# A graph layer's edge passes: degree products as two-column fp32r matmuls, and the short contractions of two helper steps widened to 128 rows

## The chip, the cores and the metric

One core of one Trainium2 chip. The metric is the device time of one execution in microseconds (us). Engines are written as the profile writes them: PE is TensorE's matmul, PEld its weight load, DVE VectorE, ACT ScalarE, POOL GpSimd, SP the queue that issues most DMAs.

## The reference

x is 2500 x 512. There are 80000 edges (src, dst), with one of 8 relations and a weight each; dst is sorted towards small numbers.

```python
# layer 0, then a layer norm
h_self = x @ W_self.T + b_self
H_all  = einsum('rod,nd->rno', W_rel, x) + b_rel[:, None, :]
agg    = segment_sum(H_all[rel, src], dst) + segment_sum(H_all[rel + R, dst], src)
x      = layernorm(x + relu(h_self + agg))        # heads = src and tails = dst, summed both ways
# layer 1: a GCN of two convolutions over the same edges, with self loops
deg    = segment_sum(w, dst) + 1
dinv   = rsqrt(deg)
conv   = dinv[dst] * sum over edges of w * dinv[src] * (x W)[src]
x      = layernorm(x + normalise(conv(relu(conv(x, W1) + b1), W2) + b2))
```

What matters here: the messages of every edge must be summed by node, once for each direction (two passes over all edges); and the degrees, the sum of the edge weights by dst.

## The kernel before

The work has four parts. **First, the table products**: for 16 relation matrices and one self matrix, x times W is made in 128-row tiles as three fp32r products of 512 columns each (high x high, high x low, low x high; lines 1317 to 1319) and written to two tables in HBM, 8 x 2560 rows of 512 in each. DVE adds the biases (line 773). For the first two matrices the bias comes from a small matmul over `bias_r` (line 1321). Beside it GpSimd scatters the edges into order of their node tile (line 514), a counting sort.

**Second, the edge passes** (`edges`, lines 1444 to 1463). The sorted edges lie in CH = 664 chunks of 128 for each pass, so c runs from 0 to 1327. For a chunk GpSimd gathers 128 rows of 512 from the table into a ring of 8 slots (line 547), DVE (in the first pass, `hots`, line 1136) or ACT (second pass, `equal`, lines 630 and 634) makes a 128 x 128 one-hot matrix `onehot` for each of 4 chunks at once, and PE multiplies the one-hot with the gathered rows into a PSUM bank (line 1462); DVE adds each pair of chunks onto its node tile (`add`, line 1168). In the first pass PE also multiplies the same one-hot with the chunk's 128 edge weights, one column (line 1461), into `ps_deg`; ACT copies four such columns at a time into `degpart` (line 606), and `degrees` (line 1123) later sums them by tile. An fp32 product is issued as two weight loads and two matmuls, so lines 1461 and 1462 have 1328 and 2656 matmuls for their 664 and 1328 products.

**What rides in the first pass.** Every engine walks the same loop over c, and each has calls in it by chunk number; constants near line 90 say at which c a step is done. DVE's `second_sort` makes the order for the second pass: 20 comparisons and 5 long scans (c = 2 to 44, line 1053), `starts` (c = 48, lines 861 to 911, some thirty small dependent operations), then for each of the 20 node tiles, every second chunk from c = 54, PE makes positions in two halves of 332 columns (`place_of`, line 1325): a 128-row fp16 product with `notbefore` (line 1330), a 128-row fp16 product with `ones_h` (line 1332), and an fp32 product of ONE row, `ones[0:1]` times offsets of `sm[0:1, 8, t]` broadcast (line 1335). DVE takes them with a predicated copy (line 1064), on which the next tile's products wait. At c = 96 come 40 fp16 products (line 1370), at c = 98 to 117 DVE's 20 reductions over them (line 1073), at c = 120 `codes`, and from c = 124 to 600 `route`: for each column DVE makes three 128 x 128 matrices (lines 932, 933, 935) and PE one fp32 product of 256 columns (line 1379). From c = 600 DVE makes a list of tiles (line 841), from c = STEPS_AT = 640 `step_tables` makes the tables for the third part: small operations on 20 partitions, 20 comparisons of 1024 columns into `begun[0:20]` (lines 989 and 992), and on PE `sums` (line 1392): 20 fp16 products of 512 columns each at c = 649, 652, 656 and 658 with 20 rows of the array (line 1395), and two more at c = 661. ACT copies their results out (line 625).

**Third, the matrix**: in the second pass PE, DVE and ACT also make 1024 blocks of a dense 2560 x 2560 weighted adjacency (lines 1142, 1152, 1472, 630, 634), which SP writes to HBM. **Fourth**, the two convolutions with that matrix (lines 1498 to 1500), small products (lines 1507 and 1513), the norms and the output.

Orders that matter for the change: DVE ends the table products with `first_list` and 7 more evictions and then makes the first one-hots; PE's first edge product waits for these. Waits are on semaphores counted (`s_prod` counts edge products, `s_dcol` ACT's copies of degrees, `s_added` DVE's additions).

## Time and profile before

| | |
|---|---|
| median of 3 runs | 3562.73 us (3560.36 to 3570.93) |
| the profiled execution, its own time | 3564.83 us |
| its span in the profile | 3563.0 us |
| mean granted clock of PE | 0.974 of 2.4 GHz |
| PE busy | 3359.1 us (94%), 14664 matmuls |
| PEld busy | 2300.2 us (65%) |
| DVE busy | 2323.5 us (65%) |
| POOL busy | 1989.9 us (56%) |
| ACT busy | 1104.2 us (31%) |
| DMA | 599.31 MB, mean 168 GB/s |

PE's busy time counts matmuls from their start to a modelled end, so overlapping ones are not counted twice and the time between two starts is the better measure of pace. `PEclk` in a row is the granted clock, 1.00 for 2.4 GHz and 0.50 for 1.2 GHz; between them it is a mean over the stretch. In rows of the timeline `x2` merges two instructions of one line, and the brackets hold the idle time of the engine ahead of it and what ended it. A tile name such as `rings` or `region_k` stands for all that is laid out in that buffer: `onehot` is in `rings`, `gathered` in `region_k`, `w0` in `lists`.

### The profile page before, as it was taken

What the parts mean: (1) busy time and instruction counts of PE and PEld (TensorE: products, weight loads), DVE (VectorE), ACT (ScalarE), POOL (GpSimd) and SP (SyncE); (2) the same over time, 40 slices, a digit from 0 to 9 for tenths busy, and PEclk for the clock granted to TensorE, in tenths of its full rate; (3) what the DMA queues carried; (4) which work ended last, traced back from release to release, by engine and by line L of the source; (5) the groups of instructions that cost most, each with busy time, mean ns of one, the idle gap of its engine ahead of it and who ended that gap; (6) DMA issues with size and microseconds to landing.
All of it is one profiled execution on the core that took longest, in us unless ns stands there. A gap on an engine that the chain in (4) does not pass through costs nothing. (4 is left out here: it accounts for less than half of the span.)

```text
span 3563.0 us, 49277 instructions
## 1 busy us (share of the span) xinstructions
PE 3359.1 (94%) x14664; PEld 2300.2 (65%) x14664; DVE 2323.5 (65%) x6000; ACT 1104.2 (31%) x2648; POOL 1989.9 (56%) x1984
## 2 busy tenths in 40 slices
PE   5999999999989899999999999998999999979998
PEld 4888888888844466666666643454554454459987
DVE  7332232322364698888888863789888888865655
ACT  3200000000000000000000002887999899843444
POOL 0677777777273566666666664765666666610000
PEclk9999999999987999999999998999999999989999
DMA  3333333333243455555555563997999899854553
GB/s 136 126 115 125 115 127 125 116 125 127 86 133 104 142 153 158 158 157 158 158 158 156 159 166 101 277 262 218 265 269 263 258 264 260 253 140 150 177 172 116
DMA packets 350225, 599.31 MB, mean 168 GB/s; under 512 B 62952, under 2 KB 196352, under 8 KB 349452
## 3 DMA queue, kind: packets, MB, share of 16 engines
q0 software_dynamic: 127536, 350.62, 35.2%
q1 hardware_dynamic: 221736, 244.85, 21.0%
q8 instruction: 125, 2.05, 0.2%
q14 instruction: 136, 1.11, 0.1%
q10 hardware_dynamic: 692, 0.68, 0.1%
HBM read 436.64 MB, written 159.29 MB: 167 GB/s over the span
## 5 line engine op out<-in xcount | busy, mean ns | idle before, releaser
L547 POOL DMA_INDIRECT region_k<-table,lists x1328 | 1341.2, 1010 | 862.6 <-PE ps L1462 699.9
L1462 PE MATMUL ps<-region_k,rings 128*128 128x512 f32 x2656 | 1445.2, 631 | 8.1 <-DMA region_k<-table,lists 4.8
L514 POOL DMA_INDIRECT sorted<-region_k,rings x625 | 626.3, 1002 | 283.1 <-issue 190.0
L1472 PEld LDWEIGHTS ps<-rings,region_k 128*128 128x128 f32 x2048 | 302.7, 192 | 446.1 <-issue 418.0
L1317 PE MATMUL ps<-w_hi,x_hi 128*128 128x512 f32 x1360 | 530.7, 390 | 34.1 <-DVE w_lo L761 34.1
L773 DVE TENSOR_TENSOR region_s<-ps,rings 128x512 f32<-128x512 f32 x280 | 193.6, 692 | 543.1 <-PE ps L1319 543.1
L1318 PE MATMUL ps<-w_lo,x_hi 128*128 128x512 f32 x1360 | 529.9, 390 | 0.0
L1319 PE MATMUL ps<-w_hi,x_lo 128*128 128x512 f32 x1360 | 529.8, 390 | 0.0
L1168 DVE TENSOR_TENSOR region_a<-ps,region_a 128x512 f32 x664 | 454.9, 685 | 110.9 <-PE ps L1462 101.0
L1462 PEld LDWEIGHTS ps<-region_k,rings 128*128 128x128 f32 x2656 | 417.9, 197 | 39.9 <-issue 33.6
L1152 DVE SCALAR_TENSOR_TENSOR rings<-rings,region_k,ps 128x128 f32<-128x128 f32 x1024 | 352.2, 344 | 117.8 <-DMA matrix<-rings 82.4
L1472 PE MATMUL ps<-rings,region_k 128*128 128x128 f32 x2048 | 349.5, 286 | 73.7 <-DVE rings L1152 69.0
L606 ACT COPY region_k<-ps 128x4 f32<-128x4 f32 x166 | 27.0, 162 | 1246.5 <-PE ps L1462 1246.5
L1379 PEld LDWEIGHTS ps<-rings 128*128 128x128 f32 x1328 | 252.9, 191 | 244.7 <-issue 182.9
L1379 PE MATMUL ps<-rings 128*128 128x256 f32 x1328 | 365.4, 380 | 6.4 <-DVE rings L935 6.4
L1461 PEld LDWEIGHTS ps<-lists,rings 128*128 128x128 f32 x1328 | 255.4, 197 | 170.3 <-issue 106.0
L1142 DVE TENSOR_SCALAR rings<-lane,region_k 128x128 f32<-128x128 f32 x1024 | 328.4, 370 | 0.2
L630 ACT ACTIVATE region_k<-lane,region_k 128x128 f32<-128x128 f32 x1024 | 323.5, 386 | 15.5 <-PE ps L1472 15.3
L1317 PEld LDWEIGHTS ps<-w_hi,x_hi 128*128 128x128 f32 x1360 | 255.8, 188 | 87.2 <-issue 34.0
L1319 PEld LDWEIGHTS ps<-w_hi,x_lo 128*128 128x128 f32 x1360 | 255.8, 188 | 53.2
L1318 PEld LDWEIGHTS ps<-w_lo,x_hi 128*128 128x128 f32 x1360 | 255.8, 188 | 53.1
L935 DVE TENSOR_SCALAR rings<-lane,region_k,lists 128x128 f32<-128x128 f32 x664 | 259.4, 391 | 0.0
(287 smaller groups left out, 3674.6 us busy)
## 6 DMA issues: line engine op xcount, KB each, us to landing
table<-region_s SPq DMA_DIRECT2D x160, 512.0 KB, 2.8
matrix<-rings SPq DMA_DIRECT2D x1024, 64.0 KB
region_b<-matrix SPq DMA_DIRECT2D x80, 640.0 KB, 3.9
region_k<-table,lists POOLq DMA_INDIRECT x1328
sorted<-region_k,rings POOLq DMA_INDIRECT x625, 2.1
region_b<-in_wrelT_dram SPq DMA_DIRECT2D x8, 1024.0 KB
region_k<-in_wrelT_dram SPq DMA_DIRECT2D x8, 1024.0 KB
region_b<-in_xT_dram SPq DMA_DIRECT2D x1, 5000.0 KB, 14.7
```

What stands on the lines that cost most here:

```text
L514: pool.indirect_dma_start(sorted0[:, :], bass.IndirectOffsetOnAxis(ap=place_i[:, j:j + 1], axis=0), records[:, j, :], None).then_inc(s_put ...
L547: pool.indirect_dma_start(gathered[:, slot, :], None, tables[n][:, :], bass.IndirectOffsetOnAxis(ap=idx_of[n][:, c - n * CH:c - n * CH + 1 ...
L630: nc.scalar.activation(into[:, i, :], lane[:, :], ACT.Abs, scale=-1.0, bias=values[:, i:i + 1]).then_inc(s_apart, 1)
L1142: nc.vector.tensor_scalar(hotW[:, k % KRING, :], lane[:, :], drelK[:, k:k + 1], wK[:, k:k + 1], ALU.is_equal, ALU.mult).then_inc(s_hotK, 1)
L1152: nc.vector.scalar_tensor_tensor(out=accA[:, k % ARING, :], in0=accA[:, (k - 1) % ARING, :], scalar=sameK[:, k:k + 1], in1=ps_inc(c, k), o ...
L1168: nc.vector.tensor_tensor(dest, psum[pair % BANKS], dest, ALU.add).then_inc(s_added, 1)
L1317: nc.tensor.matmul(into, hi, w_hi[b][:, k, :], start=(k == 0), stop=False)
L1318: nc.tensor.matmul(into, hi, w_lo[b][:, k, :], start=False, stop=False)
L1319: last = nc.tensor.matmul(into, lo, w_hi[b][:, k, :], start=False, stop=(k == KD - 1 and slot >= EARLY))
L1379: nc.tensor.matmul(psum[6 + g % 2][:, 0:2 * P], to_row[:, b, :], to_slot[:, b, :], start=(j % GC == 0), stop=(j % GC == GC - 1)).then_inc( ...
L1462: nc.tensor.matmul(psum[pair % BANKS], hot, gathered[:, slot, :], start=(c % 2 == 0), stop=(c % 2 == 1)).then_inc(s_prod, 1)
L1472: nc.tensor.matmul(ps_inc(c, k), hotS[:, k % KRING, :], hotW[:, k % KRING, :], start=True, stop=True).then_inc(s_inc, 1)
```

## The change

- **Degrees.** A new tile `pair_r` holds two fp32r columns per chunk: the rounded weights (ACT, one copy of 664 columns) and the rest, weight less rounded weight (DVE, one subtraction of 664 columns, placed ahead of the first one-hots). The degree product becomes one fp32r matmul of two columns. `onehot` is declared as fp32r at the same place in memory; the edge product reads it as fp32. ACT evicts two columns per chunk instead of one, in two copies (`degpart`, `deglow`), and DVE adds `deglow` once, at c = CH + 6 = 670. `bias_r` moves into `pair_r`'s memory.
- **Step tables.** `begun` is filled on 128 partitions; `kb[:, 7]` and `kb[:, 10]` are first set so that rows 20 to 127 contribute zeros; `sums` contracts over 128 rows.
- **Offsets of the second sort.** The one-row product of line 1335 becomes `ident` (128 x 128) times the offsets of all 128 partitions, which are equal.

```diff
+        pair_r = sb("pair_r", [P, CH, 2], F32R)
+        bias_r = pair_r[:, :, :].rearrange("p c w -> p (c w)")[:, 0:2 * D].rearrange("p (b f) -> p b f", b=2)
...
+        deglow = region_b[:, KD * NP + 2 * WIDE - CH - 64:KD * NP + 2 * WIDE - 64]
...
+        with ExitStack() as over:
+            onehot = over.enter_context(nc.sbuf_tensor("onehot", [P, 1024], F32R))[:, :].rearrange("p (h k f) -> p h k f", h=2, k=HALF)
...
+            act.wait_ge(s_weight, 1)
+            act.wait_ge(s_hmm, EARLY * TILES)
+            nc.scalar.copy(pair_r[:, :, 0], w0).then_inc(s_pairh, 1)
...
-                nc.scalar.copy(degpart[:, h * HALF:(h + 1) * HALF], ps_deg[h % 2][:, 0:HALF]).then_inc(s_dcol, 1)
+                parts = ps_deg[h % 2][:, 0:2 * HALF].rearrange("p (k w) -> p w k", w=2)
+                nc.scalar.copy(degpart[:, h * HALF:(h + 1) * HALF], parts[:, 0, :]).then_inc(s_dcol, 1)
+                nc.scalar.copy(deglow[:, h * HALF:(h + 1) * HALF], parts[:, 1, :]).then_inc(s_dcol, 1)
...
                 if c == STEPS_AT:
+                    link(nc.vector.memset(kb[:, 7, :], 2.0 * KT))
+                    link(nc.vector.memset(kb[:, 10, :], 0.0))
...
-                        last = nc.vector.tensor_scalar(begun[0:KB, t, :], number[0:KB, :], kb[0:KB, 7, t:t + 1], None, ALU.is_ge)
+                        last = nc.vector.tensor_scalar(begun[:, t, :], number[:, :], kb[:, 7, t:t + 1], None, ALU.is_ge)
...
             def degrees(part, parts):
-                if part == 0:
-                    dve.wait_ge(s_dcol, HALVES)
...
+            dve.wait_ge(s_pairh, 1)
+            nc.vector.tensor_tensor(pair_r[:, :, 1], w0, pair_r[:, :, 0].bitcast(F32), ALU.subtract).then_inc(s_pairl, 1)
             dve.wait_ge(s_hev, GEMMS)
             hots(0)
...
+                if c == CH + 6:
+                    dve.wait_ge(s_dcol, 2 * HALVES)
+                    link(nc.vector.tensor_tensor(degpart, degpart, deglow, ALU.add))
...
-                        mm = nc.tensor.matmul(into.rearrange("p (g c) -> p g c", c=GC), ones[0:1, :],
-                                              sm[0:1, 8, t, 4 * h:4 * h + 4].unsqueeze(2).to_broadcast([1, 4, GC]),
+                        mm = nc.tensor.matmul(into.rearrange("p (g c) -> p g c", c=GC), ident[:, :],
+                                              sm[:, 8, t, 4 * h:4 * h + 4].unsqueeze(2).to_broadcast([P, 4, GC]),
...
-                    weight = gains[:, t:t + 1].to_broadcast([TILES, P]) if kind == 1 else ones_h[0:TILES, :]
-                    mm = nc.tensor.matmul(ps[:, 6 + part, 0:KX], weight, begun[0:TILES, t, part * KX:(part + 1) * KX],
+                    weight = gains[:, t:t + 1].to_broadcast([P, P]) if kind == 1 else ones_h[:, :]
+                    mm = nc.tensor.matmul(ps[:, 6 + part, 0:KX], weight, begun[:, t, part * KX:(part + 1) * KX],
...
                     if 2 <= step < HALVES:
-                        pe.wait_ge(s_dcol, step - 1)
+                        pe.wait_ge(s_dcol, 2 * step - 2)
...
+                if c == 0:
+                    pe.wait_ge(s_pairl, 1)
                 if c < CH:
-                    nc.tensor.matmul(ps_deg[step % 2][:, k:k + 1], hot, w0[:, c:c + 1], start=True, stop=True)
-                nc.tensor.matmul(psum[pair % BANKS], hot, gathered[:, slot, :],
+                    nc.tensor.matmul(ps_deg[step % 2][:, 2 * k:2 * k + 2], hot, pair_r[:, c, :], start=True, stop=True)
+                nc.tensor.matmul(psum[pair % BANKS], hot.bitcast(F32), gathered[:, slot, :],
```

## Rows read from the trace of the kernel before

**Rows 1.** Busy time by stretch: engines' busy us (count), then PEclk, DMA share, GB/s

```profile
987.00:1085.00 98.00, 75.11 (x221) 38.61 (x222) 70.64 (x105) 2.11 (x13) 76.01 (x54) 0.83 0.50 145
1085.00:1196.00 111.00, 111.00 (x329) 47.54 (x328) 39.69 (x54) 1.67 (x11) 41.63 (x41) 0.82 0.33 93
1196.00:1251.00 55.00, 45.90 (x181) 25.69 (x180) 45.46 (x103) 1.42 (x9) 30.84 (x34) 0.94 0.56 159
1251.00:2045.00 794.00, 794.00 (x3203) 534.53 (x3202) 697.57 (x2320) 21.03 (x124) 499.75 (x481) 1.00 0.56 158
2045.00:2115.00 70.00, 61.72 (x215) 29.33 (x213) 57.30 (x104) 3.16 (x16) 54.63 (x51) 1.00 0.70 187
2115.00:2171.00 56.00, 52.72 (x138) 21.75 (x138) 8.24 (x13) 5.07 (x12) 17.34 (x17) 0.66 0.38 89
2250.00:3141.00 891.00, 816.06 (x3270) 441.92 (x3270) 770.49 (x2388) 780.01 (x2039) 585.10 (x613) 0.99 0.90 257
```

**Rows 2.** Groups by line, 1300 to 2000 us: what it is, busy, mean ns, idle ahead

```profile
L1461 PE MATMUL ps<-lists,rings 128*128 128x1 f32 x832 | 115.8, 208 | 0.0
L1136 DVE TENSOR_TENSOR rings<-lane,lists 128x512 f32<-128x512 f32 x104 | 72.0, 692 | 83.4 <-PE ps L1462 83.2
```

**Rows 3.** Timeline of one chunk without extra work: start us, duration us, engine, line

```profile
1207.13 0.28 PE L1461 MATMUL ps<-lists,rings 128*128 128x1 f32 x2
1207.24 0.30 PEld L1462 LDWEIGHTS ps<-region_k,rings 128*128 128x128 f32 x2
...
1207.78 0.19 PEld L1461 LDWEIGHTS ps<-lists,rings 128*128 128x128 f32 x1 [0.24 <-issue]
...
1208.21 0.28 PE L1461 MATMUL ps<-lists,rings 128*128 128x1 f32 x2
```

**Rows 4.** Timeline, PE alone, in the convolutions: between fp32r and fp32 products

```profile
3442.05 0.28 PE L1500 MATMUL ps<-high,piece_lo 128*128 128x256 f32 x1
3442.17 0.38 PE L1507 MATMUL ps<-ident,region_k 128*128 128x128 f32 x2
3442.38 1.88 PE L1513 MATMUL ps<-region_b 128*128 128x512 f32 x4
...
3444.22 0.28 PE L1499 MATMUL ps<-low_first,piece_hi 128*128 128x256 f32 x1
```

**Rows 5.** Timeline, PE alone, in the second sort: one tile's first half, full clock

```profile
1165.19 0.38 PE L1461 MATMUL ps<-lists,rings 128*128 128x1 f32 x2
...
1167.46 0.30 PE L1330 MATMUL ps<-region_b,notbefore 128*128 128x332 f16 x1
1167.60 0.30 PE L1332 MATMUL ps<-region_b,ones_h 128*128 128x332 f16 x1
1167.83 0.82 PE L1335 MATMUL ps<-region_k,ones 1*128 1x332 f32 x2
1168.59 0.32 PE L1330 MATMUL ps<-region_b,notbefore 128*128 128x332 f16 x1
...
1169.73 0.38 PE L1461 MATMUL ps<-lists,rings 128*128 128x1 f32 x2
```

**Rows 6.** Busy time by stretch, cut where the granted clock changes (columns of rows 1)

```profile
1085.00:1103.70 18.70, 18.70 (x37) 7.19 (x35) 5.61 (x8) 0.16 (x1) 4.44 (x5) 0.50 0.18 50
...
2127.70:2131.00 3.30, 3.30 (x15) 1.22 (x14) 0.26 (x1) 0.00 (x0) 1.42 (x2) 1.00 0.52 123
2131.10:2137.90 6.80, 6.80 (x16) 3.04 (x15) 0.69 (x1) 0.00 (x0) 0.94 (x1) 0.50 0.10 22
```

**Rows 7.** Timeline, PE alone, in the step tables: two runs of 20 short products

```profile
2128.23 5.93 PE L1395 MATMUL ps<-region_b,ones_h 20*128 20x512 f16 x20
...
2149.86 8.71 PE L1395 MATMUL ps<-region_b,kb 20*128 20x512 f16 x20
```

**Rows 8.** Timeline, early in the first pass: GpSimd's pace when nothing holds it

```profile
991.03 0.95 POOL L547 DMA_INDIRECT region_k<-table,lists  x1 [0.30 <-issue]
```

**Rows 9.** Groups by line and shape, whole span: a VectorE operation of 664 columns

```profile
L943 DVE TENSOR_TENSOR lists<-region_k 128x664 f32<-128x664 int32 x1 | 0.9, 851 | 0.0
```

More of the change, by code:

```diff
@@ L178, in build @@
                  region_k[:, 0:WIDE].rearrange("p (k o) -> p k o", k=KD)]
-        bias_r = sb("bias_r", [P, 2, D], F32R)
+        pair_r = sb("pair_r", [P, CH, 2], F32R)
+        bias_r = pair_r[:, :, :].rearrange("p c w -> p (c w)")[:, 0:2 * D].rearrange("p (b f) -> p b f", b=2)
         ones_r = sb("ones_r", [P, P], F32R)
@@ L228, in build @@
         records = flat_g[:, 0:2 * COLS].rearrange("p (j w) -> p j w", w=2)
+        with ExitStack() as over:
+            onehot = over.enter_context(nc.sbuf_tensor("onehot", [P, 1024], F32R))[:, :].rearrange("p (h k f) -> p h k f", h=2, k=HALF)
         rings = sb("rings", [P, 1024 + 3 * NR * P + 4 * P])
-        onehot = rings[:, 0:1024].rearrange("p (h k f) -> p h k f", h=2, k=HALF)
         bias_raw = rings[:, 0:2 * D].rearrange("p (b f) -> p b f", b=2)
@@ L378, in build @@
         s_dcol = sem("s_dcol")
+        s_weight = sem("s_weight")
+        s_pairh = sem("s_pairh")
+        s_pairl = sem("s_pairl")
         CONSTS = 11
@@ L856, in first_list @@
                 link(nc.vector.tensor_tensor(lane0, tmp0, outside0, ALU.add))
-                link(nc.vector.tensor_copy(w0, landed0[:, :, 1]))
+                nc.vector.tensor_copy(w0, landed0[:, :, 1]).then_inc(s_weight, 1)
+                dve.wait_ge(s_weight, 1)
                 link(nc.vector.tensor_scalar(tmp0, code0, 14, 31, ALU.logical_shift_right, ALU.bitwise_and))
@@ L988, in step_tables @@
                     for t in range(TILES // 2):
-                        nc.vector.tensor_scalar(begun[0:KB, t, :], number[0:KB, :], kb[0:KB, 7, t:t + 1], None, ALU.is_ge)
+                        nc.vector.tensor_scalar(begun[:, t, :], number[:, :], kb[:, 7, t:t + 1], None, ALU.is_ge)
                 elif c == STEPS_AT + 7:
                     for t in range(TILES // 2, TILES):
-                        last = nc.vector.tensor_scalar(begun[0:KB, t, :], number[0:KB, :], kb[0:KB, 7, t:t + 1], None, ALU.is_ge)
+                        last = nc.vector.tensor_scalar(begun[:, t, :], number[:, :], kb[:, 7, t:t + 1], None, ALU.is_ge)
                     last.then_inc(s_begun, 1)
@@ L1089, in _ @@
             nc.vector.memset(ones_r[64:P, :].bitcast(F32), 0.0).then_inc(s_zbias0, 1)
-            nc.vector.memset(bias_r[:, :, :].bitcast(F32), 0.0).then_inc(s_zbias, 1)
+            nc.vector.memset(bias_r.bitcast(F32), 0.0).then_inc(s_zbias, 1)
             nc.vector.memset(one[:, :], 1.0).then_inc(s_one, 1)
@@ L1388, in second_sort @@
                     mm.then_inc(s_turned, 1)
-            gains = kb[0:TILES, 10, :].bitcast(F16)
+            gains = kb[:, 10, :].bitcast(F16)
             def sums(kind, part):
                 for t in range(TILES if kind < 2 else 1):
-                    weight = gains[:, t:t + 1].to_broadcast([TILES, P]) if kind == 1 else ones_h[0:TILES, :]
-                    mm = nc.tensor.matmul(ps[:, 6 + part, 0:KX], weight, begun[0:TILES, t, part * KX:(part + 1) * KX],
+                    weight = gains[:, t:t + 1].to_broadcast([P, P]) if kind == 1 else ones_h[:, :]
+                    mm = nc.tensor.matmul(ps[:, 6 + part, 0:KX], weight, begun[:, t, part * KX:(part + 1) * KX],
                                           start=(t == 0), stop=(t == (TILES if kind < 2 else 1) - 1))
```

## The prediction

> **What bounds the kernel now.** I read the busy time by stretch first, cut at the places where the work changes, to see which engine has no idle time in each. After the table products (to 987 us, not touched but for their end) the first pass over the edges falls into six stretches [rows 1]. From 987 to 1085 POOL is busy 76 of 98 us with 54 instructions, and about 0.30 us stand ahead of each [rows 8], which fills 92 of the 98: gathers bound this stretch, one in 1.25 us, while PE is busy 75. From 1085 to 1196 (the second sort's positions) PE is busy all the time, at a mean clock of 0.82. From 1196 to 1251 DVE and POOL are the busy ones. From 1251 to 2045 (routing, chunks 128 to 600) PE has no idle time at all, at full clock. From 2045 to 2115 DVE and POOL lead again. From 2115 to 2171 (the step tables' sums) PE is busy 52.7 of 56 us at a mean clock of 0.66, with every other engine near idle. The second pass, 2250 to 3141, has no degree product; DVE, ACT and the DMAs are all near full in it and the change takes nothing out.
>
> Then the timeline inside these stretches. A chunk without extra work takes 1208.21 - 1207.13 = 1.08 us [rows 3]. Its degree product is two weight loads and two one-column matmuls. The first load of a chunk is hidden: it starts at 1207.78, 0.43 us before the matmul that uses it, as the last 512-column matmul begins. The second load starts with the first one-column matmul (1207.13) and the edge product's first load follows 0.11 us after (1207.24); nothing long runs then, so both are exposed. That is 0.22 us of the 1.08, and 2 x 0.43 are the 512-column matmuls.
>
> **Degrees, removed.** One fp32r product has one load and one matmul. The load stays hidden behind the previous chunk, the edge product's own load stays exposed: 0.22 becomes 0.11 us, a gain of 0.11 per chunk where PE bounds. In the routing stretch there are 472 such chunks: 416 degree products in 700 us [rows 2] is 1.68 us per chunk, so 1.57 after. 472 x 0.11 = 51.9 us. The next to be late there is DVE: it is busy 697.6 of 794 us [rows 1], 1.48 us per chunk, and its only wait is for PE at the first line of `hots`, 83.4 us in 104 times [rows 2], 0.80 per four chunks. The gain takes 0.44 of these, 0.36 stay. POOL needs 1.04 + 0.30 = 1.34 us per chunk [rows 1, 8], also below 1.57. So the whole 52 count. In the positions' stretch it is 41 x 0.11 = 4.5 (chunks 55 to 95), in the sums' 14 x 0.11 = 1.5 (650 to 663). In the stretches that POOL or DVE bound it is 0: the gathers hide it.
>
> No row shows an fp32r product of two columns between fp32 ones. The nearest are in the convolutions: fp32r to fp32 takes 0.12 us (3442.05 to 3442.17), as from one fp32r product to the next, and after four fp32 matmuls of 0.43 from 3442.38 (to 4.10) the fp32r product of 256 columns takes the usual 0.12 to 3444.22 [rows 4]. So a change of format costs 0 there. Bounds: 0 (all of the 0.22 goes away) and 0.30 per chunk more (below, the slower rival). I take 0.11, the row nearest in kind.
>
> **Degrees, added.** ACT's 664-column copy runs beside the last table products, ahead of its idle time; nothing waits for it but DVE's subtraction. That subtraction stands ahead of the first one-hots, on which PE's first edge product waits, and POOL's ninth gather on that: 0.85 us on the path [rows 9], 0.11 given back by the first chunk, 0.75 net, as POOL bounds what follows. ACT's second eviction of four columns is about 0.16 us per four chunks on an engine busy 21 of 794 us [rows 1]; PE needs the bank two steps later. It shows only where ACT's copies are waited for, at the sums (twice) and at the first one-hots of the second pass: 0.5 us. DVE's addition at c = 670 is 0.85 [rows 9], in a chain of DVE operations that ends in SP's first block: +0.9. `degrees` no longer waits; it did not before.
>
> **Offsets with 128 rows.** At full clock two chunks and a tile take 1169.73 - 1165.19 = 4.54 us [rows 5]. The tile's four fp16 and four fp32 passes take 2.27 of it from 1167.46, and 0.10 more in the next degree product (0.38 against 0.28 busy [rows 3, 5]), since its first load is exposed. Without gaps a half would be 2 x 0.14 (1167.46 to 1167.60) and two passes of 332 columns at 0.43 x 332/512 = 0.28: 0.84. It takes 1.13 (1167.46 to 1168.59). The rest stands at the places where the rows in use change from 128 to 1 and back: 0.23 instead of 0.14 to 1167.83, with a load exposed behind it, and about 0.10 after. With 128 rows throughout I expect the loads to hide as the one at 1207.78 does [rows 3]: a tile 1.68 instead of 2.37, 0.69 x 20 = 13.8 us. The bound below is that the load after fp16 stays exposed, 0.2 x 40 = 8 us less.
>
> The Trainium skill (TensorE: Matmul & The Clock Gate, Part 3, on what overlaps) has a weight load overlap a running matmul only where the row groups differ. By that rule these loads would all be exposed after the change and the 13.8 would be 0 or less. The trace disagrees: the load at 1207.78 ran beside a matmul of the same 128 rows.
>
> **The clock.** In the positions' stretch the granted clock is 0.82 over 111 us, so about 39 us ran at 1.2 GHz; 18.7 of them from 1085 with PE busy all the time [rows 1, 6]. In the sums PE ran 20-row products back to back from 2128.23; the clock was 1.00 to 2131.0 and 0.50 after, with PE busy 3.30 of 3.30 and 6.80 of 6.80 us [rows 6, 7]. Mean 0.66 over 56 us gives some 38 us at 1.2 GHz. So it fell without any idle time, while few rows worked. In the routing stretch and the table products, all with 128 rows and as busy, it never fell. I take it that it stays at 2.4 GHz with 128 rows. What ran at half speed then takes half: 19.6 us in the positions, 19 in the sums. Both stretches begin after a wait of PE, so a few us at 1.2 GHz stay: 2 off each, and 1 off the positions for what the other terms took there at half clock.
>
> Sums, checked from below: 80 products at 8.71/20/2 = 0.218 us [rows 7] are 17.4, 14 chunks at 0.97 are 13.6, the last two products 0.4: 31.4 us instead of 56, a gain of 24.5 including the degrees' 1.5 and the loads where rows change. Less 2 for the clock's start and 0.5 for ACT: 22. POOL has to issue 14 gathers in that time, 17.5 us: covered. The two small memsets ahead of the tables stand in DVE's chain that PE waits for: +0.35. `begun` on 128 partitions costs the same, as time goes by columns.
>
> Sum of the positions: 19.6 + 4.5 + 13.8 - 3 = 35. **All:** 52 + 35 + 22 - 0.75 - 0.35 - 0.9 = 107. The profiled execution took 3564.8 us (span 3563.0), so 3457.8; the median of the runs is 2 us below it. I forecast 3457.
>
> **Rivals.**
> 1. The clock does not care for rows. PE's waits before 1085 and before 2115 set it low, and it comes back by chance; what PE runs in between has no part in it. (The Trainium skill, same page, Part 1, says so: idle gaps of TensorE bring the clock down, sustained work brings it up.) For it: both stretches do begin after a wait. Against it: the fall at 2131 in work without a gap [rows 6, 7]. Then about 17 + 17 us of the gain go: 3491. Chance 0.12.
> 2. DVE becomes the bound in the routing stretch. It has 0.36 us per four chunks left. DVE and POOL instructions there slow each other at times; if they grow by 10% for being packed closer, DVE needs 1.63 per chunk and the gain is 472 x 0.05 = 24 instead of 52: 3485. Against: its wait was at one place only and regular. Chance 0.10.
> 3. Slower than before. Changing between fp32r and fp32, or loading fp32r weights for two columns, drains the array as a change of rows does: 0.20 + 0.10 us per chunk instead of nothing, from the gaps around line 1335. Place: line 1461's successor, in all 527 chunks that PE bounds: 158 us on top of 3457, and DVE's wait at `hots` grows: 3615. It decides from 0.22 us more per chunk on. Against: rows 4. Chance 0.04.
> 4. Loads stay exposed after fp16 (3465), or the clock's other falls after waits vanish with faster work (3450): sizes of my own case, not rivals in kind.
> 5. The change does not do what it says (the program falls back to two passes for fp32r with two columns): degrees give 0, 3515. Chance 0.03.
>
> **Numbers.** My case 0.71: 3457, with its own bounds 3442 to 3470. Range 3443 to 3493: it holds my case, rivals 1 and 2. A difference of about 0.3% (10.7 us) is what a measurement of this kernel can tell. Faster by more: 0.95; within: 0.01; slower: 0.04.
>
> **What would show it.** Right: line 1461 has 664 matmuls of two columns; the start-to-start time of a plain chunk is 0.97; the routing stretch is 742 us with the clock at 1.00; DVE's idle time at `hots` is about half; the positions' stretch is about 76 us and a tile's half 0.84; PEclk is 1.00 in the sums' stretch but for its start, which takes about 34 us; the stretches before 1085, 1196 to 1251 and 2045 to 2115 are as long as before within 3 us, the second pass within 5. Wrong: PE waits for DVE in routing, a clock of 0.50 inside the sums, or a second pass that grows because ACT now writes its one-hots as fp32r: no row shows both forms, I take 0, and each per cent of ACT's 780 us [rows 1] would be 8.

## The result, and the profile after

The changed kernel takes 3462.83 us (median of 4 runs, 3460.61 to 3463.81), the kernel before in the same session 3566.06 us (4 runs, 3560.36 to 3570.93): 0.971 of it, with a 95% interval from 0.9692 to 0.9728. The forecast was 3457. The profiled execution took 3462.19 us, its span is 3460.5 us against 3563.0: 102.5 us less, against a forecast of 107. The mean granted clock rose from 0.974 to 0.981, the matmuls fell from 14664 to 14000, which are the 664 second passes of the degree product.

Because the lines have moved: the degree product is line 1481 now (1461 before), the edge product 1482 (1462), the positions' products 1348, 1350 and 1353 (1330, 1332, 1335), the sums 1413 (1395), DVE's one-hots 1149 (1136), its last comparisons into `begun`, for which PE waits, 1007 (992).

I first cut both traces at the same places of the program: from the start of the first matmul of one chunk's edge product to that of another. The number in brackets is the time in the stretch at a granted clock of 0.50, which is 1.2 GHz; it is twice the stretch's length times what the mean clock lacks to 1.00.

| stretch (chunks) | before | after | difference | forecast |
|---|---|---|---|---|
| to chunk 0 | 988.4 | 989.8 | +1.4 | +0.75 |
| 0 to 54 | 95.5 (31.4) | 93.1 (34.2) | -2.4 | 0 |
| 54 to 96, positions | 112.0 (40.2) | 76.1 (3.4) | -35.9 | -35 |
| 96 to 128 | 55.2 (6.8) | 54.1 (6.8) | -1.1 | 0 |
| 128 to 600, routing | 794.6 (0) | 741.9 (0) | -52.7 | -51.9 |
| 600 to 649 | 66.2 (0) | 66.8 (6.8) | +0.6 | 0 |
| 649 to 664, sums | 59.4 (37.5) | 42.4 (6.8) | -17.0 | -22 + 0.35 |
| 664 to 712 | 79.0 (13.7) | 79.2 (10.2) | +0.2 | +0.9 |
| 712 to 1327, second pass | 894.9 (23.9) | 896.6 (30.7) | +1.7 | 0 |
| the rest | 417.9 | 420.6 | +2.7 | 0 |

The same from the view of the busy time by stretch, which answers to [rows 1] with its columns: positions, routing, sums (cut in two where the clock rises) and second pass.

```profile
1084.00:1159.00 75.00, 75.00 (x287) 41.76 (x285) 39.76 (x54) 2.27 (x20) 41.37 (x41) 0.99 0.50 142
1213.00:1955.00 742.00, 742.00 (x2735) 482.39 (x2734) 690.71 (x2323) 28.82 (x243) 500.99 (x482) 1.00 0.61 169
...
2143.00:3040.00 897.00, 822.34 (x3279) 445.18 (x3280) 772.66 (x2388) 780.71 (x2038) 586.90 (x613) 0.98 0.90 256
...
2024.90:2031.60 6.70, 5.11 (x13) 1.82 (x14) 3.42 (x7) 0.00 (x0) 3.59 (x3) 0.50 0.92 146
2031.80:2064.00 32.20, 28.87 (x112) 13.45 (x110) 6.05 (x9) 5.51 (x17) 13.30 (x14) 1.00 0.50 119
```

In the positions the clock went from 0.82 to 0.99. In routing PE is still without idle time; DVE is busy 690.7 us (697.6 before), but the stretch is now 742 us, so its share rose from 0.88 to 0.93. In the second pass ACT is busy 780.7 us (780.0 before): writing its one-hots as fp32r costs nothing that this shows. The sums start at 1.2 GHz and are at 2.4 GHz from about 2031.7 on.

Then the timeline of one plain chunk, which answers to [rows 3]:

```profile
1173.15 0.19 PEld L1481 LDWEIGHTS ps<-pair_r,onehot 128*128 128x128 f32 x1 [0.24 <-issue]
1173.17 0.57 PE L1481 MATMUL ps<-pair_r,onehot 128*128 128x2 f32 x1
1173.58 0.30 PEld L1482 LDWEIGHTS ps<-region_k,onehot 128*128 128x128 f32 x2 [0.24 <-issue]
1173.60 1.10 PE L1482 MATMUL ps<-region_k,onehot 128*128 128x512 f32 x2
1174.14 0.57 PE L1481 MATMUL ps<-pair_r,onehot 128*128 128x2 f32 x1
```

From one two-column matmul to the next it is 1174.14 - 1173.17 = 0.97 us, as forecast; before it was 1.08. A row's duration can reach past the start of the next matmul (0.57 us for two columns, with the next start 0.43 us later), so only starts are compared. The page counts 664 such matmuls, and the view of the waits shows for DVE in the middle of routing (1263 to 1892 us) one kind only (us in total, times, longest), 42.6 us in 80 waits over 100 groups of one-hots: 0.43 us per four chunks of the 0.80 before [rows 2], forecast 0.36.

```profile
DVE onehot L1149 <- PE ps L1482: 42.6, 80, 1.0
```

The timeline of PE in the positions, which answers to [rows 5], at full clock:

```profile
1092.68 0.30 PE L1348 MATMUL ps<-region_b,notbefore 128*128 128x332 f16 x1
1092.82 0.30 PE L1350 MATMUL ps<-region_b,ones_h 128*128 128x332 f16 x1
1092.96 0.72 PE L1353 MATMUL ps<-region_k,ident 128*128 128x332 f32 x2
1093.53 0.30 PE L1348 MATMUL ps<-region_b,notbefore 128*128 128x332 f16 x1
...
1096.31 0.30 PE L1348 MATMUL ps<-region_b,notbefore 128*128 128x332 f16 x1
```

A tile's half takes 1093.53 - 1092.68 = 0.85 us (1.13 before, forecast 0.84), and the fp32 product starts 0.14 us after the fp16 one where it took 0.23. Two chunks and a tile take 3.63 us instead of 4.54: 0.22 from the two degree products, 0.69 from the tile. The weight loads of such a half (PEld alone) show why. Before:

```profile
1167.83 0.29 PEld L1335 LDWEIGHTS ps<-region_k,ones 1*128 1x128 f32 x2 [0.27 <-issue]
1168.58 0.10 PEld L1330 LDWEIGHTS ps<-region_b,notbefore 128*128 128x128 f16 x1 [0.46 <-issue]
```

And after:

```profile
1092.83 0.33 PEld L1353 LDWEIGHTS ps<-region_k,ident 128*128 128x128 f32 x2
1093.25 0.10 PEld L1348 LDWEIGHTS ps<-region_b,notbefore 128*128 128x128 f16 x1
```

Before, each of the two loads started no more than 0.01 us ahead of the matmul that uses it (1167.83 and 1168.59 [rows 5]). Now `ident`'s first load starts at 1092.83, 0.13 us ahead, beside line 1350's matmul of the same 128 rows, and `notbefore`'s 0.28 us ahead. The Trainium skill (TensorE: Matmul & The Clock Gate, Part 3, what overlaps) allows such an overlap only for other row groups; the mechanism told ahead of that list also names loads into a background weight buffer. Here the overlap happens within the same row groups, and the term that rested on it, 13.8 us, came in all but whole (0.69 us per tile here, 13.5 us below).

### The profile page after: what moved, and what is told of

Its sections match the earlier page's. It is cut to its first block and busy times, and to the rows that moved or that the text cites. A ratio compares the mean times of both kernels' runs of the same rounds, so it can differ in the third digit from the quotient of the medians.

```text
span 3460.5 us, 48123 instructions
## 1 busy us (share of the span) xinstructions
PE 3243.7 (94%) x14000; PEld 2223.0 (64%) x14000; DVE 2317.5 (67%) x6004; ACT 1115.9 (32%) x2815; POOL 1991.8 (58%) x1984
## 5 line engine op out<-in xcount | busy, mean ns | idle before, releaser
L1482 PE MATMUL ps<-region_k,onehot 128*128 128x512 f32 x2656 | 1418.0, 625 | 7.8 <-DMA region_k<-table,lists 4.6
L1482 PEld LDWEIGHTS ps<-region_k,onehot 128*128 128x128 f32 x2656 | 414.0, 195 | 82.9 <-issue 60.6
L1481 PE MATMUL ps<-pair_r,onehot 128*128 128x2 f32 x664 | 261.5, 394 | 39.3 <-DMA region_k<-table,lists 24.2
L642 ACT ACTIVATE onehot<-lane,lists 128x128 fp32r<-128x128 f32 x664 | 210.7, 388 | 132.2 <-PE ps L1482 131.1
## 6 DMA issues: line engine op xcount, KB each, us to landing
region_b<-in_xT_dram SPq DMA_DIRECT2D x1, 5000.0 KB, 14.9
```

The lines of the kernel that those rows point to most:

```text
L642: nc.scalar.activation(into[:, i, :], lane[:, :], ACT.Abs, scale=-1.0, bias=values[:, i:i + 1]).then_inc(s_apart, 1)
L1482: nc.tensor.matmul(psum[pair % BANKS], hot.bitcast(F32), gathered[:, slot, :], start=(c % 2 == 0), stop=(c % 2 == 1)).then_inc(s_prod, 1)
```

## The experiments

In all experiments the kernel before ran on the same chip for comparison: its median was 3556.78 us (13 runs, 3548.45 to 3570.29) beside e1, e2, e3 and e8, 3560.84 (9 runs) beside e9 to e11 and 3555.59 (7 runs) beside e12. The ratios are to these; the row "before" below is the session of the changed kernel. The table uses the stretches of the first one, each from one trace of the kernel; brackets are again us at 1.2 GHz. Kernels that ran once have no ratio.

| kernel | median us (range, runs) | against before | 54 to 96 | 128 to 600 | 649 to 664 |
|---|---|---|---|---|---|
| before | 3566.06 | | 112.0 (40.2) | 794.6 | 59.4 (37.5) |
| after | 3462.83 | 0.971 | 76.1 (3.4) | 741.9 | 42.4 (6.8) |
| e1, degrees alone | 3497.07 (3489.66 to 3505.16, 4) | 0.9839 [0.981, 0.9868] | 93.1 (10.4) | 741.9 | 54.2 (30.7) |
| e12, e1 again | 3488.44 (3484.61 to 3492.86, 4) | 0.9812 [0.9793, 0.983] | 93.2 (10.4) | 741.9 | 54.3 (30.7) |
| e2, offsets alone | 3535.21 (3532.81 to 3544.37, 6) | 0.9946 [0.993, 0.9963] | 82.0 (5.9) | 794.6 | 61.1 (41.0) |
| e3, sums alone | 3543.98 (3535.59 to 3549.91, 8) | 0.996 [0.9943, 0.9977] | 108.7 (33.3) | 794.6 | 42.7 (3.4) |
| e8, degrees in two passes | 3516.21 (3514.38 to 3518.73, 4) | 0.9888 [0.9866, 0.9909] | 81.6 (5.0) | 794.6 | 41.6 (4.1) |
| e4, no degree product | 3410.62 (1) | | 72.9 (6.2) | 689.2 | 39.0 (4.4) |
| e7, sums on 32 rows | 3481.65 (1) | | 77.1 (5.5) | 741.9 | 54.3 (30.7) |
| e5, sums on 64 rows | 3460.30 (1) | | 76.4 (4.0) | 741.9 | 44.8 (10.2) |
| e6, sums on 96 rows | 3462.57 (1) | | 76.1 (3.4) | 741.9 | 40.3 (3.4) |
| e9, first one-hots early | 3454.90 (3452.88 to 3457.73, 5) | 0.9712 [0.9692, 0.9731] | 76.6 (4.5) | 741.9 | 36.5 (3.4) |
| e10, work in PE's wait | 3459.10 (3450.46 to 3463.66, 5) | 0.9726 [0.9706, 0.9745] | 76.5 (4.2) | 741.9 | 38.2 (0.3) |
| e11, e9 and e10 | 3449.96 (3448.66 to 3454.00, 5) | 0.9699 [0.9679, 0.9718] | 76.3 (3.7) | 741.9 | 35.2 (0) |

### e1 and e12: the degree part alone

The changed kernel with the other two parts undone, the two memsets and the rows of `begun` with them; e12 is the same kernel once more.

```diff
-                        mm = nc.tensor.matmul(into.rearrange("p (g c) -> p g c", c=GC), ident[:, :],
-                                              sm[:, 8, t, 4 * h:4 * h + 4].unsqueeze(2).to_broadcast([P, 4, GC]),
+                        mm = nc.tensor.matmul(into.rearrange("p (g c) -> p g c", c=GC), ones[0:1, :],
+                                              sm[0:1, 8, t, 4 * h:4 * h + 4].unsqueeze(2).to_broadcast([1, 4, GC]),
...
-                    weight = gains[:, t:t + 1].to_broadcast([P, P]) if kind == 1 else ones_h[:, :]
-                    mm = nc.tensor.matmul(ps[:, 6 + part, 0:KX], weight, begun[:, t, part * KX:(part + 1) * KX],
+                    weight = gains[:, t:t + 1].to_broadcast([TILES, P]) if kind == 1 else ones_h[0:TILES, :]
+                    mm = nc.tensor.matmul(ps[:, 6 + part, 0:KX], weight, begun[0:TILES, t, part * KX:(part + 1) * KX],
```

> The degree part alone, with the one-row and 20-row products as before. If a weight load less per chunk is the gain: 52 us in the routing stretch (795 to 742), 4 in the positions, 1 to 2 in the sums, so about 3509, and the clock still falls to 1.2 GHz inside the positions and the sums. Rival (two fp32r columns only pay together with the other parts, or DVE's added work takes it back): above 3525.

Measured: 59.7 us less than the kernel before beside it, where 57 were expected (3566 less 3509). Routing is 741.9 us and the sums still run long at 1.2 GHz (30.7 us of 54.2, before 37.5 of 59.4), but the positions take 93.1 us where the one-row product is as it was: only 10.4 us of them at 1.2 GHz, not 40.2. The second run of the same kernel was meant to tell chance from cause.

> The degree part alone once more, for its clock. In the first such profile the positions took 93 us with about 10 at 1.2 GHz, though their one-row products were left as before; before it was 112 us with 40. If the faster degree product keeps the clock up by itself: again about 93 us. If the clock in that stretch is a matter of chance as long as one-row products are in it: anything from 88 to 108 us, and runs of this kernel that differ by 10 us and more, against 3 us for the changed kernel.

Measured: 93.2 us and 10.4 us again, and 67.2 us less than the kernel before in all. Its four runs differ by 8.3 us, those of e1 by 15.5, so part of the whole time does vary while this stretch repeats. The rows of the positions' stretch (columns of [rows 1]), of e1:

```profile
1083.80:1177.00 93.20, 93.20 (x287) 38.49 (x288) 41.00 (x55) 2.27 (x20) 41.91 (x42) 0.94 0.41 117
```

and of e12:

```profile
1083.80:1177.00 93.20, 93.20 (x288) 38.49 (x288) 40.82 (x55) 2.27 (x20) 41.91 (x42) 0.94 0.41 116
```

The degree part alone lifts the clock of this stretch from 0.82 to 0.94, with the one-row products still in it. In the trace of the kernel before the clock came back at 1103.7 us and fell twice more among the same products, at 1107.1 and 1148.1; in e1 it came back at 1094.3 and stayed. My statement that rows alone decide does not hold here.

### e2: the offsets alone

The kernel before with this edit:

```diff
-                        mm = nc.tensor.matmul(into.rearrange("p (g c) -> p g c", c=GC), ones[0:1, :],
-                                              sm[0:1, 8, t, 4 * h:4 * h + 4].unsqueeze(2).to_broadcast([1, 4, GC]),
+                        mm = nc.tensor.matmul(into.rearrange("p (g c) -> p g c", c=GC), ident[:, :],
+                                              sm[:, 8, t, 4 * h:4 * h + 4].unsqueeze(2).to_broadcast([P, 4, GC]),
```

> The 128-row offsets alone. If rows in use set the clock and the exposed weight loads: 0.69 us per tile (14 us) and 17 to 18 us of clock, so 31 us less, about 3535, positions' stretch about 81 us with PEclk at 1.00 but for its start. Rival (the clock follows PE's waits alone): 14 us less, about 3552, PEclk about 0.82 still.

The busy time of its positions:

```profile
1084.00:1166.00 82.00, 82.00 (x330) 47.85 (x330) 40.67 (x56) 1.67 (x11) 41.65 (x41) 0.96 0.46 126
```

30 us less than before, 5.9 us at 1.2 GHz; routing is the same and the sums are not shorter (61.1 us against 59.4). The whole kernel took 21.6 us less than the kernel before beside it, where 31 were expected.

### e3: the sums alone

The kernel before with the step tables' part of the change:

```diff
+                    link(nc.vector.memset(kb[:, 7, :], 2.0 * KT))
+                    link(nc.vector.memset(kb[:, 10, :], 0.0))
...
-                        last = nc.vector.tensor_scalar(begun[0:KB, t, :], number[0:KB, :], kb[0:KB, 7, t:t + 1], None, ALU.is_ge)
+                        last = nc.vector.tensor_scalar(begun[:, t, :], number[:, :], kb[:, 7, t:t + 1], None, ALU.is_ge)
...
-                    weight = gains[:, t:t + 1].to_broadcast([TILES, P]) if kind == 1 else ones_h[0:TILES, :]
+                    weight = gains[:, t:t + 1].to_broadcast([P, P]) if kind == 1 else ones_h[:, :]
```

> The 128-row sums alone. If rows set the clock: the 80 sums at 0.218 us but for the first few, 15 us less, about 3551. Rival (waits alone set it): within 3 us of before, sums' stretch still at a mean clock near 0.66.

The sums' stretch is 42.7 us, 3.4 of them at 1.2 GHz; the positions keep 33.3 us at 1.2 GHz. The whole kernel took 12.8 us less, where 15 were expected. So in these traces the positions run long at 1.2 GHz where the fp32 degree product and the one-row products stand together (before, e3), and changing either of the two takes most of that away (e1, e2). The positions add up once the clock is counted by itself, as half of the time at 1.2 GHz that is gone. e1 is 18.9 us shorter than before: 4.5 from the degree products and (40.2 - 10.4)/2 = 14.9 from the clock. e2 is 30.0 shorter: 13.8 and 17.2. The full change is 35.9 shorter: 4.5, 13.8 and 18.4. Each of these sums is 0.5 to 1.0 too large, which may be what the first terms took at half clock; the forecast had 1 off for that. In these traces the clock's gain is had once: the parts give 18.9 and 30.0 singly and 35.9 together.

The timed runs do not show that overlap. By the traces' spans the three parts alone gain 72.0 (e1), 31.0 and 14.8 us, 117.8 together, against 102.5 for the full change. By the medians, each against the kernel before beside it, they gain 59.7 or 67.2 (e1, e12), 21.6 and 12.8, 94.1 to 101.5 together, against 103.2. The kept trace of the kernel before took 3564.83 us where 13 runs have a median of 3556.78, and e3's is of the longest of its 8 executions. Both may hold more time at 1.2 GHz than is usual, and then e1 and e2 singly give less in the positions than 18.9 and 30.0. How much of the overlap is real stays open.

### e4: no degree product

Leaves out the degree product from chunk 8 on, so the degrees hold other numbers.

```diff
-                if c < CH:
+                if c < 8:
                     nc.tensor.matmul(ps_deg[step % 2][:, 2 * k:2 * k + 2], hot, pair_r[:, c, :], start=True, stop=True)
```

> The changed kernel without degree products from chunk 8 on (the degrees are left out, all else stays). If DVE is next in the routing stretch with 0.36 us to spare per four chunks: the 0.11 us per chunk that is still exposed can't all be gained, 742 us becomes about 700, DVE's wait at its one-hots is gone and PE begins to wait for DVE. If PE would stay the bound: 742 - 52 = 690 us.

The busy time of its routing stretch:

```profile
1208.00:1897.00 689.00, 689.00 (x2258) 430.38 (x2257) 688.42 (x2329) 28.76 (x243) 494.10 (x480) 1.00 0.65 181
```

Another 52.7 us, 0.11 per chunk, and 1.46 us per chunk in all. PE has no idle time even now; DVE is busy 688.4 of 689.0 us and waits for nothing in the middle of the stretch, nor does PE wait for it, so of the two cases expected it is the second. DVE's busy time for these chunks was 697.6 [rows 1], then 690.7, and is 688.4 here: packed closer, its instructions did not grow. So DVE was not the bound at 742 us; it stands level with PE at 689, and a next gain there would have to come from both.

### e8: two columns in two passes

```diff
-                    nc.tensor.matmul(ps_deg[step % 2][:, 2 * k:2 * k + 2], hot, pair_r[:, c, :], start=True, stop=True)
+                    nc.tensor.matmul(ps_deg[step % 2][:, 2 * k:2 * k + 2], hot.bitcast(F32), pair_r[:, c, :].bitcast(F32), start=True, stop=True)
```

> The changed kernel with the degree product issued as fp32 on the same two columns: all added copies, waits and evictions stay, only the single pass is gone. If the gain is the load and matmul less: 58 us more than the changed kernel, about 3521, routing stretch 795 us again, and line 1481 with 1328 matmuls. If the format or the new layout brought something else: the difference is clearly not 58. Against before less the gains of the other two parts it also shows the price of the added operations: 0 to 3 us.

Routing is 794.6 us, as before; the positions are 5.5 us longer than with the full change. All of the added work (ACT's copies, DVE's subtraction and addition, two columns) is in this kernel and costs nothing that routing shows: the gain of the degree part is the removed load and matmul. Its whole time is 53.4 us above the changed kernel's in the other session; by the two ratios to the kernel before, 0.9888 and 0.971, it is 63; 58 were expected. At 3516 it is where the forecast's fifth rival had it, 3515, which says what the change would have been worth with that pass kept.

### e5, e6 and e7: how many rows the sums need

The changed kernel with n = 64, 96 and 32 rows in the sums, all else equal. Rows from 20 on hold zeros in `begun` or in `gains`.

```diff
-                    weight = gains[:, t:t + 1].to_broadcast([P, P]) if kind == 1 else ones_h[:, :]
+                    weight = gains[0:n, t:t + 1].to_broadcast([n, P]) if kind == 1 else ones_h[0:n, :]
-                    mm = nc.tensor.matmul(ps[:, 6 + part, 0:KX], weight, begun[:, t, part * KX:(part + 1) * KX],
+                    mm = nc.tensor.matmul(ps[:, 6 + part, 0:KX], weight, begun[0:n, t, part * KX:(part + 1) * KX],
```

> The changed kernel with sums over 64 rows of the array (rows 64 to 127 hold zeros, so nothing changes in the result). Rows theory: the clock falls inside the sums at least once more than in the changed kernel or just holds; open where between 20 and 128 it turns. Waits theory: as in the changed kernel, 4.48 us for each of the last three sets of 20.

> The same with 96 rows. Rows theory: as in the changed kernel or nearly, with a drain where 96 and 128 rows meet (0.1 to 0.3 us, ten times). Waits theory: as in the changed kernel.

> The same with 32 rows. Rows theory: the clock falls inside the sums as with 20 rows, sets of 20 take up to 8.7 us, the sums' stretch is 10 to 18 us longer. Waits theory: as in the changed kernel.

With 32 rows 30.7 us ran at 1.2 GHz, exactly what 20 rows gave in e1; with 64 rows 10.2, with 96 rows 3.4. PE alone, the four sets of 20 products, in e7:

```profile
2027.34 7.74 PE L1413 MATMUL ps<-region_b,ones_h 32*128 32x512 f16 x20 [1.88 <-DVE region_b L1007]
2039.88 4.49 PE L1413 MATMUL ps<-region_b,ones_h 32*128 32x512 f16 x20
2048.71 5.27 PE L1413 MATMUL ps<-region_b,kb 32*128 32x512 f16 x20 [0.27 <-ACT region_k L637]
2058.05 8.71 PE L1413 MATMUL ps<-region_b,kb 32*128 32x512 f16 x20
```

A set takes 4.49 us at 2.4 GHz and 8.71 at 1.2. The fourth starts with no wait at all ahead of it and runs wholly at half clock. With 96 rows (e6) only the first, after PE's wait, is long:

```profile
2024.45 6.18 PE L1413 MATMUL ps<-region_b,ones_h 96*128 96x512 f16 x20 [2.48 <-DVE region_b L1007]
...
2033.37 4.48 PE L1413 MATMUL ps<-region_b,ones_h 96*128 96x512 f16 x20
...
2042.00 4.49 PE L1413 MATMUL ps<-region_b,kb 96*128 96x512 f16 x20 [0.27 <-ACT region_k L637]
...
2048.27 4.48 PE L1413 MATMUL ps<-region_b,kb 96*128 96x512 f16 x20
```

In these three the number of matmuls, their columns and their pace at full clock are the same and PE waits at the same places. The wait for `begun` differs from trace to trace (1.88 us with 32 rows, 2.38 with 64, 2.48 with 96, 3.72 with 128), and it is shortest where most time ran at 1.2 GHz. So in the sums the rows used do decide, and rows that hold zeros count as used. With 64 rows (e5) the last three sets take 4.49 us each, which both theories allowed; only the fall behind the first wait is longer, 10.2 us. It is e7's fourth set that tells the theories apart. Each of e5 to e7 is one trace, but all fourteen agree: the stretch has 30.7 to 41.0 us at 1.2 GHz in the five with 20 or 32 rows and 0 to 10.2 in the nine with 64 or more.

### e9, e10 and e11: what is left in the sums

The timeline of the changed kernel shows what is left of 649 to 664: PE's wait of 3.72 us for `begun`, a first set of 7.05 us instead of 4.48 as the clock fell in that wait (it is 0.50 from 2024.90 on, above), and PE's wait of 3.15 us at chunk 664.

```profile
2026.49 7.05 PE L1413 MATMUL ps<-region_b,ones_h 128*128 128x512 f16 x20 [3.72 <-DVE region_b L1007]
...
2036.28 4.48 PE L1413 MATMUL ps<-region_b,ones_h 128*128 128x512 f16 x20
...
2044.91 4.49 PE L1413 MATMUL ps<-region_b,kb 128*128 128x512 f16 x20 [0.27 <-ACT region_k L637]
...
2051.17 4.48 PE L1413 MATMUL ps<-region_b,kb 128*128 128x512 f16 x20
...
2064.09 2.41 PE L1482 MATMUL ps<-region_k,onehot 128*128 128x512 f32 x5 [3.15 <-ACT onehot L646]
```

That last wait is for ACT, which evicts the sums and the last degrees first and only then makes the second pass's first one-hots (ACT alone):

```profile
2061.09 1.03 ACT L637 COPY region_k<-ps 128x1024 f32<-128x1024 f32 x1
2061.99 1.29 ACT L642 ACTIVATE onehot<-lane,lists 128x128 fp32r<-128x128 f32 x4
2063.31 0.72 ACT L646 ACTIVATE onehot<-onehot,one 128x512 fp32r<-128x512 f32 x1
```

e9 makes them earlier, ahead of ACT's last wait for degrees:

```diff
             for h in range(HALVES):
+                if h == HALVES - 1:
+                    hots(HALVES)
                 act.wait_ge(s_prod, (h + 1) * HALF)
...
-                if step + 1 < 2 * HALVES:
+                if HALVES < step + 1 < 2 * HALVES:
```

> The changed kernel with ACT making the first one-hots of the second pass ahead of its last copies of the first. My prediction left out that PE waits for them at chunk 664 (3.1 us before). If that wait is on the path: 2 to 3 us less, PE's wait there gone. If the tables' chain (ACT's copy at the same place, then DVE) leads: 0, or 2 us more.

e10 gives PE 16 fp16 products of 332 columns into an unused bank before its wait for `begun`:

```diff
+                    for _ in range(16):
+                        nc.tensor.matmul(ps[:, 7, 0:CH // 2], ones_h[:, :], number[:, 0:CH // 2], start=True, stop=True)
                     pe.wait_ge(s_begun, 1)
```

> The changed kernel with 16 products of 332 columns, whose result nothing reads, ahead of PE's wait for the sums' tables. They fill 2.3 of the 3.7 us that PE waits. If that wait lets the clock fall in the first set of sums: 7.05 becomes about 4.5 us, 2 to 3 us less. If the fall comes anyway: 0.

e11 is both.

> Both of these: the sum, 4 to 6 us less than the changed kernel (about 3458), if they are independent. If both only uncover the same next wait: no better than the better of them.

The stretch is 36.5, 38.2 and 35.2 us against 42.4. In e9 PE goes from chunk 663 to 664 without a wait:

```profile
2059.32 0.57 PE L1483 MATMUL ps<-pair_r,onehot 128*128 128x2 f32 x1
2059.75 6.68 PE L1484 MATMUL ps<-region_k,onehot 128*128 128x512 f32 x15
```

In e10 the first set takes 4.49 us and the wait at chunk 664 is as it was:

```profile
2024.32 2.42 PE L1438 MATMUL ps<-number,ones_h 128*128 128x332 f16 x16
2026.59 4.49 PE L1413 MATMUL ps<-region_b,ones_h 128*128 128x512 f16 x20
...
2061.63 8.64 PE L1484 MATMUL ps<-region_k,onehot 128*128 128x512 f32 x16 [3.15 <-ACT onehot L646]
```

e11 has the lowest median, 3449.96 us. Its range (up to 3454.00) doesn't reach that of the changed kernel (from 3460.61), but the two did not run beside each other, and their ratios to the kernel before, 0.9699 and 0.971, have intervals that overlap. The traces show 7.2 us in the stretch; the rest of the 12.9 us between the medians is not explained. Nor are the stretch's gains all due to the edits. In e9 3.15 of the 5.9 us is the wait that is gone; the others come from a shorter wait for `begun` (2.01 us against 3.72) and the shorter first set behind it (6.18 against 7.05), which the edit does not touch; e5 to e7 had the shorter wait too. In e10 the first set gives 2.56 of the 4.2 us, and most of the rest is again that `begun` was ready sooner. So the edits give 3.15 and 2.56 us, near the 2 to 3 expected of each, and 5.7 together (4 to 6 expected, and about 3458 for the whole, which is 8 us more than came). The ratios of e9 and e10, 0.9712 and 0.9726, don't tell them from the changed kernel.

## Where the forecast was right and where wrong, step by step

**Degrees removed: right.** -52.7 against -51.9 in routing. e8 shows that all of it is the removed pass, e4 that the same 0.11 us per chunk comes off again if the other pass goes. Changing between fp32r and fp32 costs nothing: the chunk is 0.97, which refutes the slower rival. For the degree products in the positions 4.5 us were forecast; e8's difference is 5.5, of which (5.0 - 3.4)/2 = 0.8 is the clock.

**DVE the next bound: refuted** as a rival at 742 us. Its idle time at the one-hots was 0.43 us per four chunks, above the 0.36 of the forecast; e4 used it up. The rival had DVE's instructions grow by 10% when packed closer. They did not.

**Offsets' rows: right.** 0.69 us per tile, both by the plain tile and by e1 against the full change: 93.1 - 76.1 = 17.0, of which (10.4 - 3.4)/2 = 3.5 is the clock and 13.5 the twenty tiles. Rival 4's loads that stay exposed did not come.

**The clock in the positions: right size, wrong reason.** 18.4 us came in the kept traces, 17.6 after the allowance were forecast (19.6 less 2). But the step "it stays at 2.4 GHz with 128 rows", taken as the cause, said that without the offsets' part the clock would stay low. e1 and e12 had 14.9 of the 18.4 without it. With both the fp32 degree product and the one-row work the clock was down for 33 to 40 us (before, e3), with the one-row work and the one-pass degree product for 10. What of the degree product does that (its second load, its second one-column matmul, or that the same rows of work stand closer) I didn't separate: it stays open. The fp32 degree product alone doesn't do it either: e2 and e8 have it without one-row products, and only 5.9 and 5.0 us at 1.2 GHz. So that the size came out right was partly luck: either part alone would have given most of it. These are two traces with both and four without one of them, and the two with both are of executions longer than the median of their kernel.

**The clock in the sums: right.** Rival 1, that rows play no part, is refuted here by e5 to e7. The Trainium skill (TensorE: Matmul & The Clock Gate, Part 1) lets the clock gate follow how busy TensorE is; that speaks for the long first set behind a wait, and e10, which fills the wait, does take it back (7.05 to 4.49 us). But the fourth set of e7 ran at half speed with no wait ahead of it, and with 96 rows the same set at the same place did not, so how busy is also a matter of rows, by the runs here.

**The sums' size: the step that missed.** Forecast 22, measured 17.0 in the stretch by chunks. The clock gave (37.5 - 6.8)/2 = 15.4 of these, where 17 was forecast for it (19 less 2). "Checked from below: 31.4" listed products and chunks but no wait, though the 56 us that it was taken from hold nearly all of one (PE is idle 3.28 us of them [rows 1]): PE waits 3.09 us for ACT at chunk 664 in the kernel before as well, and this wait stays (3.15). That is 3.1 of the 5. Then PE waits for `begun` 3.72 us where it was 2.43: 1.3, of which 0.35 was forecast as the memsets' cost. In e1, e5, e6 and e7, with the same work up to there but for e1's memsets, it was 1.71, 2.38, 2.48 and 1.88, so most of it looks like chance of one trace. The first set at half clock, 2.6 us, was all but covered by the 2 allowed. In the kernel before the sum of known pieces at their own clock, set against the stretch, would have shown the wait.

**The small additions: about right, one is open.** Chunk 0 came 1.4 us later; the subtraction takes 0.84 there, as forecast, and PE's first product waits for the one-hots behind it (one line of PE and two of DVE):

```profile
988.14 0.84 DVE L1184 TENSOR_TENSOR pair_r<-lists,pair_r 128x664 fp32r<-128x664 f32 x1
988.89 1.29 DVE L1149 TENSOR_TENSOR onehot<-lane,lists 128x512 fp32r<-128x512 f32 x2
989.63 0.27 PE L1481 MATMUL ps<-pair_r,onehot 128*128 128x2 f32 x1 [2.14 <-DVE onehot L1149]
```

But chunks 0 to 54 together then took 2.4 us less, which I had not forecast, and so did most kernels with the degree part (93.1 to 94.3 us, e9 95.1, against 95.5 to 95.6 in before, e2 and e3). Why the stretch that gathers bound shortens, I can't say. The addition at c = 670 (0.85 us on DVE) shows nowhere: 664 to 712 is 79.2 against 79.0, and 78.8 both in e1, which has it, and in e2, which has not, at the same 10.2 us at 1.2 GHz. The last +4.4 us, from chunk 712 to the end, lie in the spread of the fourteen traces: from chunk 712 to 1327 they take 886.1 to 898.5 us and the rest 417.9 to 425.5, and e1 and e12, the same kernel, differ by 6.9 and 2.9 there.

Together, from the table: too little came at the sums (4.65, the memsets' 0.35 being in the forecast there), at the start (0.65), from 600 to 649 (0.6) and after chunk 712 (4.4), 10.3 us in all. Too much came from 0 to 54 and 96 to 128 (3.5), in routing (0.8), in the positions (0.9) and at chunk 670 (0.7), 5.9. The difference is 4.4, and by the spans 107 - 102.5 = 4.5. So that the total is within 6 us of the forecast owes something to errors of both signs.

## What to carry to other kernels

Where PE bounds a stretch and an fp32 product of a few columns rides beside long ones, its price is its exposed load, not its columns: two rounded fp32r columns in one pass cost one load (0.11 us) where fp32 costs two. Look at the granted clock in every stretch whose products use few rows, and give them all 128 rows, with zeros if need be; but measure the parts together, for what one part gives back of the clock another may give back too. When a stretch is forecast from its pieces, put the same pieces together for the kernel before first: what they don't explain there (here a wait of 3.1 us) will still be there after.

## What the runs showed of the hardware

- The granted clock depends on the rows that fp16 products of 512 columns use: in the stretch of 80 such products and 15 chunks, 30.7 to 41.0 us ran at 1.2 GHz with 20 rows (four traces), 30.7 with 32, 10.2 with 64, 3.4 with 96 and 0 to 6.8 with 128 (seven traces). The added rows held zeros and counted all the same.
- A one-row fp32 product of 332 columns, forty times among full-size work, ran with 10 us at 1.2 GHz in its stretch where the degree product beside it was one fp32r pass (two traces), and with 33 to 40 where it was two fp32 passes (two traces).
- A change of the rows in use (128, 1, 128) exposes weight loads that otherwise run beside the matmul ahead: 1.13 against 0.85 us per half.
- DVE kept pace when its work was packed from 0.88 to 0.999 of the time (697.6 of 794, 690.7 of 742, 688.4 of 689 us busy).
- Kernels with few-row products varied more from run to run: 15.5 us (e1), 8.3 (e12), 11.6 (e2), 14.3 (e3), 22 (before, 13 runs beside e1) against 3.2 (after), 4.4 (e8), 4.9 (e9) and 5.3 (e11). The number of runs differs, and e10, with 128 rows throughout, varied by 13.2. Within a kernel the longer executions tend to have the lower granted clock: in e1 3492.98 and 3489.66 us at 0.978 and 0.979, 3501.16 and 3505.16 at 0.975; of the 13 runs before, the fastest 3548.45 at 0.977, the slowest 3570.29 at 0.971. In which stretch they lost it is not on record.
